# Middle stage between two expert mixtures: scores of the next batch ahead of the logits of this one, norms on ScalarE

## The edit

In each turn of the loop TensorE now takes the flips and scores of batch b+1 first, then the logits of batch b, then the readout of b+1, and last the two matmuls that rank the experts of b. Both norms go from VectorE (subtract, multiply) to ScalarE (scale and bias), for which VectorE makes the bias, minus mean times rstd, by one small instruction for each batch; only the norm of batch 0's first pass stays. The 16 rounds of `pick` of batch b-1 go into the turn of batch b, as 2, 7 and 7, and the softmax is cut in two. The counts of flips follow the new order.

```diff
+FLIPS = {what: TPB * n for n, what in enumerate(
+    [("x", 0)] + [what for b in range(BATCH - 1) for what in (("x", b + 1), ("h", b))] + [("h", BATCH - 1)])}
...
         def _(act):
+            def normed(b):
+                act.wait_ge(S["shift1"], b)
+                for t in range(TPB):
+                    n = tile(b, t)
+                    sc.activation(xn[:, t, :], x[:, n, :], ACT.Identity, bias=shift[:, n:n + 1], scale=rstd[:, n:n + 1]).then_inc(S["xn"], 1)
+            def hidden(b):
+                act.wait_ge(S["shift2"], b + 1)
+                for t in range(TPB):
+                    n = tile(b, t)
+                    sc.activation(hn[:, n, :], x[:, n, :], ACT.Identity, bias=shift2[:, t:t + 1], scale=rstd2[:, t:t + 1]).then_inc(S["hn"], 1)
...
             normed_out(0)
-            softmax(0)
+            normed(1)
+            exponents(0)
+            attention_out(0)
             for b in range(BATCH):
-                hidden_out(b)
-                act.wait_ge(S["lsh"], b + 1)
-                sc.activation(r["prob"][:, :, :], r["logit"][:, :, :], ACT.Exp).then_inc(S["le"], 1)
-                if b + 1 < BATCH:
+                ahead = b + 1 < BATCH
+                if ahead:
                     normed_out(b + 1)
-                    softmax(b + 1)
+                hidden(b)
+                hidden_out(b, (0, 1))
+                if ahead:
+                    exponents(b + 1)
+                hidden_out(b, (2, 3))
+                exponents_of_logits(b)
+                if ahead:
+                    attention_out(b + 1)
+                if b + 2 < BATCH:
+                    normed(b + 2)
...
         def _(dve):
+            def shift_of(b):
+                of_batch = slice(tile(b, 0), tile(b + 1, 0))
+                dve.wait_ge(S["rstd"], b + 1)
+                v.scalar_tensor_tensor(shift[:, of_batch], mv[:, of_batch, 0], -1.0, rstd[:, of_batch], ALU.mult, ALU.mult).then_inc(S["shift1"], 1)
+            def shift_of_hidden(b):
+                dve.wait_ge(S["rstd2"], b + 1)
+                v.scalar_tensor_tensor(shift2[:, :], mv2[:, :, 0], -1.0, rstd2[:, :], ALU.mult, ALU.mult).then_inc(S["shift2"], 1)
...
             residual(0)
-            hidden(0)
-            statistics(2)
             for b in range(BATCH):
-                if b + 1 < BATCH:
-                    normed(b + 1)
+                ahead = b + 1 < BATCH
                 if b > 0:
-                    pick(b - 1, range(PICKS[1], PICKS[2]))
+                    run_starts(b - 1)
+                    pick(b - 1, range(0, 2))
+                shift_of_hidden(b)
+                if b == 0:
+                    statistics(2)
+                else:
+                    pick(b - 1, range(2, 9))
+                if ahead:
+                    softmax(b + 1)
+                if b == 0:
+                    add_tables(3)
+                    shift_of(2)
+                    statistics(3)
+                else:
+                    pick(b - 1, range(9, ROUNDS))
                     list_runs(b - 1)
+                if b == 1:
+                    shift_of(3)
+                if ahead:
+                    shares(b + 1)
                 shift_logits(b)
                 choose_experts(b)
-                if b == 0:
-                    add_tables(3)
-                    statistics(3)
-                run_starts(b)
-                pick(b, range(0, PICKS[0]))
-                if b + 1 < BATCH:
-                    softmax(b + 1)
-                    pick(b, range(PICKS[0], PICKS[1]))
+                if ahead:
                     residual(b + 1)
-                    hidden(b + 1)
-            pick(BATCH - 1, range(PICKS[0], PICKS[2]))
+            run_starts(BATCH - 1)
+            pick(BATCH - 1, range(0, ROUNDS))
             list_runs(BATCH - 1)
...
         def _(pe):
             attended(0)
-            logits(0)
             for b in range(BATCH):
                 if b + 1 < BATCH:
                     xn_flips(b + 1)
-                if 0 < b < BATCH - 1:
                     scores(b + 1)
...
+                logits(b)
                 if b + 1 < BATCH:
                     attended(b + 1)
-                    logits(b + 1)
+                run_keys(b)
```

More of the change, by code:

```diff
@@ L1734, in _ @@
             groups(pe, tiles)
-PICKS = (5, 10, P // 8)
+FLIPS = {what: TPB * n for n, what in enumerate(
+    [("x", 0)] + [what for b in range(BATCH - 1) for what in (("x", b + 1), ("h", b))] + [("h", BATCH - 1)])}
+ROUNDS = P // 8
 def middle(nc, a, m, c, dram):
@@ L1771, in middle @@
         top_l = sb("top_l", [P, TPB])
+        shift, shift2 = sb("shift", [P, TILES]), sb("shift2", [P, TPB])
         r = {n: sb("r_" + n, [P, TPB, size]) for n, size in (("prob", N), ("logit", N), ("value", 8), ("total", 1), ("mask", N))}
@@ L1780, in middle @@
         names = ("w mask ctx ct cts xn ft fe s shift e p pt pts o x3 hn logit lsh le masked ranked "
-                 "slotted rows_out own var rstd var2 rstd2 shared runs").split()
+                 "slotted rows_out own var rstd var2 rstd2 shared runs shift1 shift2").split()
         S = {n: sem(n) for n in names}
@@ L1841, in _, with exponents, attention_out, hidden_out @@
             sc = nc.scalar
+            def normed(b):
[8 more added lines that the diff above has]
+                    sc.activation(hn[:, n, :], x[:, n, :], ACT.Identity, bias=shift2[:, t:t + 1], scale=rstd2[:, t:t + 1]).then_inc(S["hn"], 1)
             def normed_out(b):
                 for t in range(TPB):
-                    act.wait_ge(S["ft"], b * 2 * TPB + t + 1)
+                    act.wait_ge(S["ft"], FLIPS["x", b] + t + 1)
                     sc.activation(xn_t[:, :, t * P:(t + 1) * P], ps[:, t % 2, :].rearrange("p (c q) -> p c q", q=P), ACT.Copy).then_inc(S["fe"], 1)
-            def softmax(b):
+            def exponents(b):
                 act.wait_ge(S["shift"], b + 1)
                 sc.activation(att[:, :, :], att[:, :, :], ACT.Exp).then_inc(S["e"], 1)
+            def attention_out(b):
                 act.wait_ge(S["pt"], b + 1)
                 sc.activation(att_t[:, :, :].rearrange("p t q -> p (t q)"), ps[0:KEYS, 5, :], ACT.Copy).then_inc(S["pts"], 1)
-            def hidden_out(b):
-                for t in range(TPB):
-                    act.wait_ge(S["ft"], b * 2 * TPB + TPB + t + 1)
+            def hidden_out(b, tiles):
+                for t in tiles:
+                    act.wait_ge(S["ft"], FLIPS["h", b] + t + 1)
                     since(act, S["logit"], b * TPB + t - 1)
                     sc.activation(hn_t[:, t % 2, :, :].rearrange("p c q -> p (c q)"), ps[:, t % 2, :], ACT.Copy).then_inc(S["fe"], 1)
+            def exponents_of_logits(b):
+                act.wait_ge(S["lsh"], b + 1)
+                sc.activation(r["prob"][:, :, :], r["logit"][:, :, :], ACT.Exp).then_inc(S["le"], 1)
             for half in range(2):
@@ L1912, in softmax, with shares @@
                 v.tensor_tensor(att[:, :, :], att[:, :, :], top[:, :].unsqueeze(2).to_broadcast([P, TPB, KEYS]), ALU.subtract).then_inc(S["shift"], 1)
+            def shares(b):
                 dve.wait_ge(S["e"], b + 1)
@@ L1931, in residual @@
                 v.tensor_scalar(var2[:, :], mv2[:, :, 1], EPS, None, ALU.add).then_inc(S["var2"], 1)
[L1933 to L1936, removed]
             def shift_logits(b):
@@ L1979, in pick @@
                     own.run(v.max(eight, src))
-                    if n < P // 8 - 1:
+                    if n < ROUNDS - 1:
                         own.run(v.match_replace(left[:, :], eight, src, 0.0))
@@ L2000, in _ @@
             statistics(1)
+            shift_of(1)
             softmax(0)
+            shares(0)
             add_tables(2)
             residual(0)
-            hidden(0)
-            statistics(2)
             for b in range(BATCH):
-                if b + 1 < BATCH:
-                    normed(b + 1)
+                ahead = b + 1 < BATCH
                 if b > 0:
-                    pick(b - 1, range(PICKS[1], PICKS[2]))
+                    run_starts(b - 1)
[13 more added lines that the diff above has]
+                    pick(b - 1, range(9, ROUNDS))
                     list_runs(b - 1)
+                if b == 1:
+                    shift_of(3)
+                if ahead:
+                    shares(b + 1)
                 shift_logits(b)
                 choose_experts(b)
-                if b == 0:
-                    add_tables(3)
-                    statistics(3)
-                run_starts(b)
-                pick(b, range(0, PICKS[0]))
-                if b + 1 < BATCH:
-                    softmax(b + 1)
-                    pick(b, range(PICKS[0], PICKS[1]))
+                if ahead:
                     residual(b + 1)
-                    hidden(b + 1)
-            pick(BATCH - 1, range(PICKS[0], PICKS[2]))
+            run_starts(BATCH - 1)
+            pick(BATCH - 1, range(0, ROUNDS))
             list_runs(BATCH - 1)
@@ L2041, in xn_flips @@
```

(26 more changed lines are left out.)

## The program it belongs to

```python
# layer 1 attention: q = layernorm(x), keys and values = ctx (64 per batch)
scores = jnp.einsum('bsd,bmd->bsm', hidden_states, memory_tokens) * scale
scores = jnp.where(memory_mask[:, None, :], scores, neg_inf)
attn = jax.nn.softmax(scores, axis=-1)
readout = jnp.einsum('bsm,bmd->bsd', attn, memory_tokens)
x = x + jnp.where(valid_b[:, None, None], readout, 0)
# router of the layer 1 mixture: 32 experts, 8 of them for each token
h = layernorm(x)
probs = jax.nn.softmax(h @ router_w.T, axis=-1)
rw, sel = jax.lax.top_k(probs, 8)
```

## Baseline

| what | before |
|---|---|
| median of 3 runs | 1870.79 us (1867.31 to 1873.43) |
| profiled execution, own time | 1873.3 us |
| its span | 1871.5 us |
| granted TensorE clock, mean of the span | 0.894 |
| busy: TensorE, VectorE, ScalarE, GpSimd | 83%, 73%, 55%, 42% |
| first input load of the middle stage issued at | 925.30 us |
| first mixture work of layer 1 with TensorE busy, about | 1140 us |

### Its profile

One profiled execution on the slowest core, in us unless ns is written; L12 is line 12 of the kernel. 1 busy time (PEld: TensorE's weight loads), 2 busy tenths in 40 slices (PEclk: granted clock), 3 DMA queues, 4 the chain that ended last, 5 costly groups with the idle time before them and its releaser, 6 DMA issues. The chain is left out here.

```text
span 1871.5 us, 34143 instructions
## 1 busy us (share of the span) xinstructions
PE 1560.5 (83%) x8796; PEld 1193.5 (64%) x8797; DVE 1372.7 (73%) x2797; ACT 1021.7 (55%) x1941; POOL 784.5 (42%) x542
## 2 busy tenths in 40 slices
PE   4477898898797699999666534999999999999990
PEld 3445667667474577777455423888878788888880
DVE  6735867768674567766377764999999899999982
ACT  1124645546260466666311113888888888888870
POOL 5100010110302424555201113688788788888871
PEclk9588999999897799999856556999999999999995
DMA  9125536453431735855541125887888888998778
GB/s 336 70 60 119 113 80 150 91 136 74 95 82 46 211 101 134 204 101 101 110 181 54 52 90 137 210 181 156 194 198 179 183 166 211 221 224 178 129 126 296
DMA packets 169996, 270.55 MB, mean 145 GB/s; under 512 B 20416, under 2 KB 96192, under 8 KB 168192
## 3 DMA queue, kind: packets, MB, share of 16 engines
q0 software_dynamic: 49008, 117.24, 31.5%
q1 hardware_dynamic: 120896, 152.18, 28.5%
HBM read 153.72 MB, written 89.06 MB: 130 GB/s over the span
## 5 line engine op out<-in xcount | busy, mean ns | idle before, releaser
L1598 DVE TENSOR_TENSOR moe_w_lo<-moe_w_up,moe_w_hi 128x1536 fp32r<-128x1536 f32 (+1 forms) x216 | 408.6, 1892 | 13.2 <-ACT moe_w_hi L1477 11.5
L1477 ACT ACTIVATE moe_w_hi<-moe_w_up 128x1536 fp32r (+3 forms) x216 | 343.3, 1590 | 8.2 <-issue 8.2
L1693 PE MATMUL psum<-moe_w_hi,moe_rows_hi 128*128 128x384 f32 (+1 forms) x864 | 322.4, 373 | 5.6 <-DVE moe_rows_lo L1592 5.6
L1418 POOL DMA_INDIRECT moe_rows<-moe_rows,moe_ids x200 | 292.3, 1461 | 67.5 <-issue 57.9
L1694 PE MATMUL psum<-moe_w_lo,moe_rows_hi 128*128 128x384 f32 (+1 forms) x864 | 304.0, 352 | 0.0
L1695 PE MATMUL psum<-moe_w_hi,moe_rows_lo 128*128 128x384 f32 (+1 forms) x864 | 303.9, 352 | 0.0
L1719 PE MATMUL psum<-moe_w_down,moe_hid_t 128*128 (+1 forms) x544 | 268.6, 592 | 1.9 <-DVE moe_tail_t L1586 1.3
L1434 POOL DMA_INDIRECT moe_sum<-moe_res,moe_ids x100 | 179.1, 1791 | 104.6 <-ACT moe_res L1520 54.7
L1434 POOL DMA_INDIRECT moe_other<-moe_res,moe_ids x100 | 176.5, 1765 | 88.6 <-ACT moe_res L1520 28.9
L1592 DVE TENSOR_TENSOR moe_rows_lo<-psum,moe_rows_hi 128x512 fp32r<-128x512 f32 x216 | 148.9, 689 | 51.3 <-issue 39.7
L719 ACT ACTIVATE prob<-psum,neg_top 128x128 f32<-128x128 f32 (+3 forms) x256 | 133.3, 529 | 87.5 <-DVE neg_top L849 77.6
(11 more groups left out here) (279 smaller groups left out, 2837.0 us busy)
## 6 DMA issues: line engine op xcount, KB each, us to landing
moe_w_up<-in_L_ffn_w_gate SPq DMA_DIRECT2D x32, 384.0 KB
moe_w_up<-in_L_ffn_w_up SPq DMA_DIRECT2D x32, 384.0 KB
q_st<-q_hi SPq DMA_DIRECT2D x64, 128.0 KB, 2.8
k_st<-k_hi SPq DMA_DIRECT2D x64, 128.0 KB, 2.9
k_st<-k_lo SPq DMA_DIRECT2D x64, 128.0 KB, 3.0
q_st<-q_lo SPq DMA_DIRECT2D x64, 128.0 KB, 2.9
moe_w_down<-in_L_ffn_w_down SPq DMA_DIRECT2D x32, 256.0 KB
moe_w_down<-in_L_ffn_w_down SPq DMA_DIRECT2D x64, 128.0 KB
```

Of the source, the lines that this page charges most:

```text
L1418: pool.indirect_dma_start(rows[u][:, :], None, d["rows"], bass.IndirectOffsetOnAxis(ids[:, t:t + 1], 0)).then_inc(gathered[u], 16)
L1477: sc.activation(w_hi[u % SPLITS][:, :], w_up[:, bass.ds(at * DC, DC), :].rearrange("p a n -> p (a n)"), ACT.Copy).then_inc(T["wh"], 1)
L1598: v.tensor_tensor(w_lo[u % SPLITS][:, :], w_up[:, bass.ds(at * DC, DC), :].rearrange("p a n -> p (a n)"), w_hi[u % SPLITS][:, :].bitcast(F ...
L1693: mm(ps[:, 2 + i, 0:2 * I], hi, w_h, start=(k == 0), stop=False)
```

## A guess before measuring

The prediction took a chain hopping between engines to bound the middle stage. Three turns at 30 us each save about 27 us, the last batch loses about 2, giving 1846 us, range 1836 to 1857.

## Measured

The kernel now needs 1.6% less time.

| what | before | after |
|---|---|---|
| median of 4 runs each | 1872.11 us (1867.31 to 1875.09) | 1842.2 us (1838.17 to 1852.57) |
| ratio after / before | | 0.9842, 95% interval 0.9813 to 0.9872 |
| span of the profiled execution | 1871.5 us | 1843.5 us |
| granted TensorE clock, mean of the span | 0.894 | 0.904 |
| busy: TensorE, VectorE, ScalarE, GpSimd | 83%, 73%, 55%, 42% | 84%, 74%, 57%, 43% |

The account below looks back on a forecast made before the run.

Parts of the forecast that it names:

- The stage is bound by a chain of hops, with neither VectorE nor TensorE full.: Middle stage, 38.9 us a batch: a chain hopping between engines binds; VectorE busy 14.5 of 20 us, TensorE 11.6.
- What is left in series is TensorE's own order, 30 us a turn, with VectorE a little under.: Each turn: flips 3.8, scores 3.8, logits about 10, readout to variance 10.8, choice of experts 1.5 us; VectorE slightly shorter.
- the logits with their flips: TensorE's logits in each turn: about 10 us, from 12.3 us between variance and 1019.88 less about 2 for the norm.
- its low end: 1836 us for the kernel, if TensorE, with fewer idle gaps, is granted the higher clock in the logits.
- the choice of experts: In each turn, stands ahead of the residual on VectorE and should add about 1.5 us to 28.4 us.
- the 27 forecast: Middle stage: the three turns, 116.8 us before, were to save about 27 us at 30 us a turn.
- VectorE gets shorter by the two norms.: In a turn, VectorE at 14.5 of 20 us loses two norms and stays a little under 30 us.
- The last turn loses about 2 us.: Last batch: norm starts behind two picking rounds, on ScalarE; logits wait for batch 2's whole picking; about 2 us lost.
- The readout still waiting for VectorE: Middle stage: flips and scores would only lengthen the way to the logits by 7.6 us; kernel near 1879 us.
- The total.: Whole kernel: 1846 us, range 1836 to 1857; chance of faster by over 0.3% 0.95, within 0.3% 0.03, slower 0.02.

## Afterwards

### What held of the prediction, and which step of it failed

The main cause of the result is the new order: it puts the flips and scores of the next batch ahead of this batch's logits, and the picking beside them, and so closes waits of VectorE. With the new order alone, norms on VectorE, the three turns of the stage, from the second variance of batch 0 to that of batch 3, fell from 116.8 to 86.1 us and the kernel ran in 1845.35 us; with the norms moved as well the turns are 78.6 us and the kernel runs in 1842.2, from 1872.1 before. Part of the picking moved into a fourth and last turn; with that turn the order alone saves 28.5 us, and order and norms together 36.3. Over all four turns 22.8 us of what was saved are idle time of VectorE and 13.2 are work that left it, in the main the norms. Three of its waits make up 21.5 of the 22.8 us: for the logits (12.9 us before, 1.4 after), for the matmuls that rank the experts, which stood behind the scores (7.1 and 0.5), and for GpSimd's power in the second norm (4.6 and 1.1).

- *The stage is bound by a chain of hops, with neither VectorE nor TensorE full.* This held. Moving the norms to ScalarE in the old order took 10.5 us of work from VectorE in the three turns and made them 8.0 us longer; the kernel took 1882.58 us, against 1872.58 for the kernel before, run together with it (ratio 1.0043, interval 1.0022 to 1.0063). The Trainium skill, page "Perfetto Trace Analysis", section "Identifying the Most-Contended Engine", calls the engine with the highest occupancy the most contended and says "Optimize this engine first." VectorE was that engine in these turns (busy 86.3 of 116.7 us, TensorE 78.1 and its weight loads 59.6). If that is read as taking work off the engine, the norms alone should have gained, and the measurement decides against this reading: the engine was not busy for 30.4 us of the turns, most of it in waits. What paid was closing its waits.
- *What is left in series is TensorE's own order, 30 us a turn, with VectorE a little under.* This is the step that failed. The turns are 25.1, 26.8 and 26.7 us, and up to the readout VectorE sets them: it waits 1.1 us in all in the second, putting two norms back on it there made the turn 3.4 us longer, and 1.9 us more work on TensorE left it within 0.1 us. TensorE waits for VectorE's softmax 3.0, 3.3 and 3.9 us before the readout's flips, so its own order would take 23.6 us in the second turn (26.83 less 3.26) and not 30. The largest mis-sized term is the logits with their flips. They were put at 10 us, as at the lower clock (10.3 in the second turn before); the range named the higher one as its low end. In the changed kernel TensorE's rows show no wait from the readout at 962.6 us to the first logits at 978.3, and the granted clock rises on the way: the last 16 logit matmuls take 1.93 us, where they took 3.46 in the old order. So in the second turn flips and logits lasted from about 1003.6 to 1009.5 us, 6 instead of 10, and TensorE dropped below VectorE. The second mis-sized term is the choice of experts: it was put at 1.5 us, for which no row was given, and it added nothing, since from the readout's flips to the next variance are 10.84 us in both kernels. The third is that 1.1 us of the next flips already ran ahead of the variance. The clock in the logits is a small part of the gain: had flips and logits taken 10.3 us in the new order, the readout would have started 1.4, 1.2 and 0.1 us later in the three turns, about 2.7 us in all, an estimate from the rows of both kernels. The three turns gave 38.2 us instead of the 27 forecast.
- *VectorE gets shorter by the two norms.* Held in size: 27.5 us busy in the second turn before, 23.7 after. But "a little under" 30 us did not follow from the figures given: 14.5 of 20 us, less two norms of 1.92, are about 24 us busy in a turn of 38.9, an estimate that the measured 23.7 bears out; with gaps and waits it became 26.8. In the new order the move is worth 7.5 us over the three turns, in the old one they got 8 longer, half of it by scores at the lower clock: here the same edit paid only where the engine that it relieves was the one that set the length.
- *The last turn loses about 2 us.* It lost 1.9: the last list came 31.13 us after the variance of batch 3 instead of 29.25. Of the two reasons given, one held: the norm on ScalarE started 2.1 us behind the variance instead of 1.3 and took 1.0 us more. The logits did not wait for the picking: VectorE had finished it and still waited 1.38 us for them.
- *The readout still waiting for VectorE, named as the way to a slower result.* It was there in part: TensorE waited 3.0 to 3.9 us for it in a turn, where it had waited 9.45, 7.75 and 7.74.
- *Not foreseen: a loss ahead of the first turn, 1.0 us between the two traces.* The first norm on ScalarE (batch 1) was put in front of the first exponential, and the table load of the exponential came behind it, onto the path. VectorE also waits 1.12 us for GpSimd before it can make the bias of that norm. The load is in the timeline of ScalarE in the changed kernel, and the two waits of VectorE in its own timeline:

```profile
954.75 2.94 ACT L1850 ACTIVATE m_xn<-m_x_sb,m_shift,m_rstd 128x512 f32<-128x512 f32 x4 [4.68 <-DVE m_shift L1938]
957.71 1.28 ACT L1866 ACT_TABLE_LOAD   x1
959.00 0.42 ACT L1866 ACTIVATE m_att<-m_att 128x256 f32<-128x256 f32 x1
```

```profile
954.55 0.16 DVE L1938 SCALAR_TENSOR_TENSOR m_shift<-m_mv,m_rstd 128x4 f32<-128x4 f32 x1 [1.12 <-POOL m_rstd L1827]
...
959.45 0.42 DVE L1955 TENSOR_REDUCE m_den<-m_att 128x4 f32<-128x256 f32 x1 [3.03 <-ACT m_att L1866]
```

  Before, the load ran at 946.64 us, while ScalarE had nothing to do, and the wait was 0.48 us. In the changed kernel 1.31 us lie between the end of the norm and the exponential. The Trainium skill, page "ScalarE: Activation LUTs", section "What ACT_TABLE_LOAD costs", gives about 1283 ns for the load; the trace agrees with 1.28 us. With the norms back on VectorE the load stood off the path again, and from the first norm's variance to batch 0's second variance were 25.7 us instead of 28.0. The 1.0 us understates the loss: before, this stretch took 27.05 us in a trace in which the scores in it ran at the lower clock (6.93 us, 3.96 after). In the kernel before with transposes put into TensorE's gaps, whose program is the same up to batch 0's readout, they took 3.89 us and the stretch 24.2, so the new placing costs about 3.8 us, an estimate from these two traces.
- *The total.* 1846 us was forecast and 1842.2 measured, nearer than the terms were, and that is luck: the changed stretches gained 35.3 us in the two traces where 25 were forecast, while stretches with unchanged instructions were 7.3 us longer in the trace after. Their scatter over the kernels measured here is of that size (3.5, 2.9 and 4.4 us from the shortest to the longest), so it counts as scatter.

What stays open: how much the placing of the 16 rounds of picking (2, 7, 7) gives apart from TensorE's order was not tried, nor were the turns measured in the new order at the lower clock throughout, nor the new order with the first exponential ahead of the first norm on ScalarE.

### What to carry to other kernels

Before an instruction is moved off the busiest engine, see whether that engine waits: in a chain of hops, reorder first, so that another batch's work fills the waits, and only then relieve the engine that has become full. Recheck the speed of TensorE's terms after a reordering: matmuls that ran at half the clock behind gaps can run at full clock once the gaps close. Put the first use of a ScalarE function where the engine idles, since its table load stands right ahead of it.

### What the runs showed of the hardware

The same four-tile norm, 128 x 512 from SBUF to SBUF, took 2.93 us on ScalarE with a scale and a bias of one value for each partition, 0.73 us a tile, and 1.92 us on VectorE, 0.48 a tile. One instruction by itself took 0.81 us on ScalarE and 0.54 on VectorE on average, as neighbours overlap; a plain copy of 128 x 512 out of PSUM took ScalarE 0.60. The Trainium skill, page "ScalarE: Activation LUTs", section "What ACT_TABLE_LOAD costs", adds about 93 ns for each such pointer operand; the difference seen here, 0.21 us (0.81 less 0.60) for two of them with another source memory, is of that order.

Filling TensorE's gaps with transposes did not hold the higher clock in the way that the new order did: in the third turn of the kernel with the old order and such transposes it ran 8 flips in 1.11 us right behind the filling, and from 1050.2 us on 4 more in 1.09 us, at about half the pace, in the middle of its logits; in the last turn, at the higher clock, the same 4 took 0.63.
